# A Mamba-2 layer: the skip product with D moves from a ScalarE pass over the x tile into VectorE's sum

## The diff under test

ScalarE's pass `skip_term` is gone. The store of the x tile takes `xT` itself, once its SiLU is done, and the next SiLU of a tile into `xT` or `c_nx` waits for the stores so far; the waits on that store before writes to `cv` and `sg_out` go. VectorE's sum of `p_y` and the loaded tile becomes four operations, one for each 128 columns (two heads), each of which multiplies the loaded x by its column of D and adds `p_y`. The columns of D are kept for four half groups instead of two.

```diff
--- before.py
+++ after.py
@@ -142,7 +142,7 @@
         wo_lo = sb("wo_lo", [P, TH, DIM], F32R)
         acc = sb("acc", [P, C, DIM])
         tm = sb("tm", [P, 2, 3, C, HH])
-        d_par = sb("d_par", [P, 2, TH])
+        d_par = sb("d_par", [P, 4, TH])
         b_nx = sb("b_nx", [P, C, P])
         c_nx = sb("c_nx", [P, C, P])
         g_nx = sb("g_nx", [P, C, P])
@@ -210,7 +210,6 @@
         s_m = sem("s_m")
         s_xdt = sem("s_xdt")
         s_xdec = sem("s_xdec")
-        s_dx = sem("s_dx")
         s_dxst = sem("s_dxst")
         s_dpar = sem("s_dpar")
         s_est = sem("s_est")
@@ -454,7 +453,7 @@
             def store_x(t, src):
 
                 n = fixed((t.g * 2 + t.target) * (C * P * 2 * CH) + CH + t.i * P)
-                ge(sp, s_dx, t.x + 1)
+                ge(sp, s_silu, t.n + 1)
                 dst = at(sgx_d, n, [[2 * CH, P], [P * 2 * CH, C], [1, P]])
                 sp.dma_start(dst, src[:].rearrange("p (c l) -> p c l", c=C)).then_inc(s_dxst, 16)
 
@@ -538,12 +537,12 @@
             for t in first[EARLY + 4:]:
                 load_tile(t)
                 if first[t.T.base - 2].kind == "x":
-                    store_x(first[t.T.base - 2], sg_out)
+                    store_x(first[t.T.base - 2], xT)
             for t in tiles_of_unit(0, 0):
                 load_tile(t)
             for t in first[-2:]:
                 if t.kind == "x":
-                    store_x(t, sg_out)
+                    store_x(t, xT)
             store_gate(first[-1])
             for t in tiles_of_unit(0, 1):
                 load_tile(t)
@@ -562,7 +561,7 @@
                         load_seg(g, u + 2) if u + 2 < UNITS else load_seg(g + 1, u + 2 - UNITS)
                     load_gate(g, u)
                     for t in (x_before(g, u - 1) if u else [] if is_first(g) else x_before(g - 1, UNITS - 1)):
-                        store_x(t, cv)
+                        store_x(t, xT)
                     if u == 1:
                         load_half_group(g, 1)
                     if u == 2:
@@ -595,13 +594,11 @@
 
                 ge(pool, s_whi, t.T + 1)
                 ge(pool, s_taps, t.conv2.times(3))
-                if t.kind == "x":
-                    ge(pool, s_dx, t.x - 4)
                 pool.tensor_tensor(w_lo[:, t.slot].rearrange("p k n -> p (k n)"), w_raw[:, t.slot, 0:KD * P],
                                    w_hi[:, t.slot].rearrange("p k n -> p (k n)").bitcast(F32),
                                    ALU.subtract).then_inc(s_wlo, 1)
                 if t.kind == "x":
-                    pool.tensor_copy(d_par[:, t.target % 2, t.i:t.i + 1],
+                    pool.tensor_copy(d_par[:, (2 * t.g + t.target) % 4, t.i:t.i + 1],
                                      w_raw[:, t.slot, KD * P + 5:KD * P + 6]).then_inc(s_dpar, 1)
                 pool.tensor_copy(w_par[:, t.slot], w_raw[:, t.slot, KD * P:WROW]).then_inc(s_wpar, 1)
 
@@ -753,8 +750,6 @@
                 else:
                     if b == 0:
                         ge(act, s_sgst, t.n.times(16))
-                        if not t.target:
-                            ge(act, s_dxst, t.x.times(16))
                     act.activation(sg_out[:, cs], pa[:, b], ACT.Silu).then_inc(s_pa, 1)
 
             def tap0(t):
@@ -762,8 +757,6 @@
                 ge(act, s_wpar, t.T + 1)
                 ge(act, s_pa, t.T.times(2) + 2)
                 ge(act, s_silu, t.n)
-                if t.target:
-                    ge(act, s_dxst, t.x.times(16))
                 act.activation(cv[:], raw[:], ACT.Identity, scale=w_par[:, t.slot, 3:4],
                                bias=w_par[:, t.slot, 4:5]).then_inc(s_tap0, 1)
 
@@ -771,19 +764,11 @@
                 if t.conv:
                     ge(act, s_taps, (t.n + 1).times(3))
                     ge(act, s_xb, t.n.times(2))
+                    ge(act, s_dxst, t.x.times(16))
                     dst = c_nx[:].rearrange("p c l -> p (c l)") if t.kind == "C" else xT[:]
                     if t.kind == "C":
                         ge(act, s_bc, At(t.g, 5, 5 if t.target else 0))
                     act.activation(dst, cv[:], ACT.Silu).then_inc(s_silu, 1)
-
-            def skip_term(t, dst):
-
-                ge(act, s_dpar, t.x + 1)
-                ge(act, s_silu, t.n + 1)
-                if not t.target:
-                    ge(act, s_dxst, t.x.times(16))
-                act.activation(dst[:], xT[:], ACT.Copy,
-                               scale=d_par[:, t.target % 2, t.i:t.i + 1]).then_inc(s_dx, 1)
 
             def seg_exp(g, u):
                 g, u = (g + 1, 0) if u == UNITS else (g, u)
@@ -863,8 +848,6 @@
                 if t.conv:
                     act.wait_ge(s_part, 3)
                     silu(t)
-                    if t.kind == "x":
-                        skip_term(t, sg_out)
             act.preload_act_table(ACT.Exp)
             seg_exp(0, 0)
             act.preload_act_table(ACT.Silu)
@@ -912,8 +895,6 @@
                         split_wo(g, u // C)
                     if now and now[0].conv:
                         silu(now[0])
-                    for t in x_before(g, u):
-                        skip_term(t, cv)
                     if is_last(g) and u > C:
                         act.preload_act_table(ACT.Silu)
                         ffn_silu(u - C - 1)
@@ -1012,7 +993,13 @@
                 U = unit(g, u)
                 ge(dve, s_yd, U + 1)
                 ge(dve, s_sgld[u % 2], At(g, 128, 16 * (u // 2 + 1)))
-                dve.tensor_tensor(sgx_in[:, 1], p_y[:], sgx_in[:, 1], ALU.add).then_inc(s_y, 1)
+                h = 2 * g + u // C
+                ge(dve, s_dpar, TH * (h + 1))
+                for t in range(TH):
+                    ins = dve.scalar_tensor_tensor(out=sgx_in[:, 1, t], in0=sgx_in[:, 1, t],
+                                                   scalar=d_par[:, h % 4, t:t + 1], in1=p_y[:, t],
+                                                   op0=ALU.mult, op1=ALU.add)
+                ins.then_inc(s_y, 1)
 
             def next_state(g, u):
```

## The program it belongs to

```python
xn = _layernorm(x)                                  # x: (1, 1024, 512)
proj = xn @ in_proj_w.T                             # gate | x, B, C | dt
hBC = silu(causal_conv1d(hBC, conv_w, 4 taps) + conv_b)
x, Bm, Cm = split(hBC)                              # x: 128 heads of 64; 8 groups of B and C
D_residual = D[None, None, :, None] * x
# chunked scan, chunks of 128 rows:
Y_diag = einsum('bclsh,bcshp->bclhp', (C B^T) * exp(segment_sum(A dt)), x * dt)
Y_off  = einsum('bclhn,bchpn->bclhp', C, states) * exp(cumsum(A dt))
y = (Y_diag + Y_off) + D_residual
y = rmsnorm(y) * norm_w * silu(gate)
s = y @ out_proj_w.T
out = x_in + s * silu(ffn_with_lora(xn))
```

## The kernel as it stood

| | before |
|---|---|
| time, median of 3 (range) | 1892.52 us (1890.63 to 1893.08) |
| the profiled execution | 1890.77 us, span 1889.1 us |
| TensorE matmuls busy (PE) | 1756.0 us, 93% |
| VectorE busy (DVE) | 1401.6 us, 74% |
| ScalarE busy (ACT) | 1169.9 us, 62% |
| GpSimd busy (POOL) | 1249.1 us, 66% |
| mean granted TensorE clock, share of full | 0.97 |

### Profiler output for the unedited kernel

How to read it: one execution, slowest core, us unless ns; L and a number is a source line. 1 busy time by engine, 2 the same in 40 slices (tenths; PEclk the granted TensorE clock), 3 DMA queues, 4 the chain that set the end, 5 groups by cost and what they waited for, 6 DMA issues and landing times. The chain is left out here.

```text
span 1889.1 us, 29042 instructions
## 1 busy us (share of the span) xinstructions
PE 1756.0 (93%) x10246; PEld 1332.4 (71%) x10372; DVE 1401.6 (74%) x1590; ACT 1169.9 (62%) x1528; POOL 1249.1 (66%) x1238
## 2 busy tenths in 40 slices
PE   6788999999999999999998999999999999999895
PEld 4566777677776767767776777767777677767674
DVE  7767785977868776777859778687877778687654
ACT  4356665767566666656757666666766666666552
POOL 5327676677657776676767776577766777577563
PEclk9899999999999999999999999999999999999898
DMA  3335444444445444454354444444444543454331
GB/s 114 106 118 171 131 136 143 144 152 142 135 137 164 147 144 145 130 161 142 132 147 149 150 129 143 141 153 147 155 135 130 171 147 125 138 193 155 114 113 67
DMA packets 214867, 264.14 MB, mean 140 GB/s; under 512 B 17377, under 2 KB 153697, under 8 KB 214724
## 3 DMA queue, kind: packets, MB, share of 16 engines
q1 hardware_dynamic: 214724, 262.28, 44.6%
HBM read 190.01 MB, written 72.22 MB: 139 GB/s over the span
## 5 line engine op out<-in xcount | busy, mean ns | idle before, releaser
L1218 PE MATMUL pa<-xn_hi,w_hi 128*128 128x512 f32 x1160 | 499.4, 431 | 12.5 <-ACT sg_out L758 9.6
L1218 PE MATMUL pa<-xn_lo,w_hi 128*128 128x512 f32 x1160 | 466.9, 402 | 0.0
L1218 PE MATMUL pa<-xn_hi,w_lo 128*128 128x512 f32 x1160 | 466.1, 402 | 0.0
L958 DVE SCALAR_TENSOR_TENSOR cv<-raw,w_par,cv 128x1023 f32<-128x1023 f32 (+2 forms) x240 | 364.5, 1519 | 66.7 <-ACT cv L767 58.3
L600 POOL TENSOR_TENSOR w_lo<-w_raw,w_hi 128x512 fp32r<-128x512 f32 x144 | 206.4, 1434 | 232.9 <-issue 126.8
L647 POOL TENSOR_TENSOR yg_lo<-yg,yg_hi 128x512 fp32r<-128x512 f32 x128 | 206.7, 1615 | 185.5 <-ACT yg_hi L798 185.5
L1218 PEld LDWEIGHTS pa<-xn_hi,w_hi 128*128 128x128 f32 x1160 | 225.9, 195 | 63.2 <-issue 15.9
L1218 PEld LDWEIGHTS pa<-xn_hi,w_lo 128*128 128x128 f32 x1160 | 223.2, 192 | 54.6
L1218 PEld LDWEIGHTS pa<-xn_lo,w_hi 128*128 128x128 f32 x1160 | 224.6, 194 | 48.1 <-issue 0.2
L752 ACT ACTIVATE raw<-pa 128x512 f32<-128x512 f32 x160 | 93.1, 593 | 266.1 <-PE pa L1218 265.9
L623 POOL TENSOR_TENSOR xdt<-x_tm,tm 128x512 f32<-128x512 f32 x128 | 134.7, 1053 | 144.4 <-PE p_y L1273 90.2
(11 more groups left out here) (201 smaller groups left out, 3270.0 us busy)
## 6 DMA issues: line engine op xcount, KB each, us to landing
sgx_in<-sgx_d SPq DMA_DIRECT2D x128, 512.0 KB, 3.7
eb<-e_d SPq DMA_DIRECT2D x112, 512.0 KB, 4.2
w_raw<-w_in SPq DMA_DIRECT2D x145, 260.0 KB, 4.0
sgx_d<-sg_out SPq DMA_DIRECT2D x68, 512.0 KB, 5.6
sgx_d<-cv SPq DMA_DIRECT2D x60, 512.0 KB, 3.5
wo_raw<-w_out SPq DMA_DIRECT2D x16, 1032.0 KB, 6.0
acc<-hidden SPq DMA_DIRECT2D x4, 512.0 KB, 5.2
seg_r<-seg_d SPq DMA_DIRECT2D x128, 6.0 KB
```

The lines of the kernel that those rows point to most:

```text
L958: dve.scalar_tensor_tensor(out=cv[:, j:L], in0=raw[:, 0:L - j], scalar=w_par[:, t.slot, 3 - j:4 - j], in1=cv[:, j:L], op0=ALU.mult, op1=AL ...
L1218: ins = pe.matmul(out, a, b, start=first and i == 0, stop=last and i == n - 1)
```

## A guess before measuring

TensorE, busy for 93% of the span, was taken to bound the kernel. About 14 us for the four sums, less a 3 us credit for the stores, gave +11 us net: 1903.5 us, range 1890 to 1918.

## Timing with the edit

The kernel needs nearly the same time, 0.35% more.

| | before | after |
|---|---|---|
| median of 20 runs (range) | 1890.43 us (1882.69 to 1894.19) | 1895.72 us (1886.65 to 1904.36) |
| ratio, 95% interval | | 1.0035 [1.0022, 1.0048] |
| span of the profiled execution | 1889.1 us | 1894.0 us |

What follows compares the result with a forecast made beforehand.

Steps and rivals of the forecast that it cites:

- The sums cost about 14 us: VectorE's sum cut into four: paid where TensorE already waits for VectorE, 11.5 to 23 us, likely about 14 us.
- estimated 0.46 us more a unit: VectorE's sum in each of 128 units: four operations 1.16 us, one 0.692; 59 us of busy time in all.
- most units swallow it: Most of the sums' 59 us is swallowed, because VectorE idles before the sum and the clamp in most units.
- 25 waits times one sum or two: TensorE's 18 + 7 waits for VectorE's PSUM copies, each behind its unit's sum, partly the previous unit's: 11.5 to 23 us.
- The 74 us removed are hardly on the path: ScalarE's 64 products, about 1.15 us each, had slack, so removing them hardly shortens the path.
- I credit 3 us: Taking `cv` and the gate tile out of the x stores may shorten TensorE's 9.6 us of gate-tile waits by 3 us.
- The strongest way to the other side: Short VectorE operations overlap, cost little more than one; earlier ScalarE work and freed `cv` shorten double-tile waits: about 1884 us; faster 0.17.

## Looking back

### Why the prediction was right, by two misses that cancelled

The forecast was +11 us net, to 1903.5 us, from 14 us for the cut sums less 3 us for ScalarE. The measured time, 1895.72 us after 1890.43 (+0.35%), lies on that side and in the range. But both terms were far too small, and they had opposite signs: that the net came out near was luck. In what follows, a unit is one chunk's work, 16 to a group; its length is the time from its first matmul into `p_y` to the next unit's, a mean over groups 1 to 6.

**The main cause.** Two effects oppose each other, for the greater part on the same path: VectorE's gapless work ahead of the copy for which TensorE waits, in units 1 and 9 of each group, which split the output weights. The kernel before with only its sum cut into four took 1911.93 us, 22.6 us more (ratio 1.011 [1.0092, 1.0127]). The changed kernel with the sum left in one operation (and the product with D left out) took 1858.73 us, 30.6 us less than before (0.9838 [0.9819, 0.9856]). On that kernel the four sums cost 37.0 us (1895.72 less 1858.73), so the slower VectorE half ate the gain of the ScalarE half and 6 us more. Seen from the other side, with the four sums in place, ScalarE's half gave 16.2 us (1911.93 less 1895.72).

**"The sums cost about 14 us".** The size of one was right: estimated 0.46 us more a unit, measured 0.43. That most units swallow it was right too: thirteen of sixteen changed by 0.37 us together. The step that failed is the multiplication, 25 waits times one sum or two. In unit 9 the change lengthened the unit by 2.2 us (the four sums alone by 2.0), not by 0.46 to 0.92. Half of that is a longer wait for the copy `b_nx` (7.7 us in seven waits, 1.1 each), because other VectorE operations changed with the shift; the other half lies behind the wait, where the matmuls ran at a lower clock. VectorE from the sum of unit 8 to that copy in unit 9, in one group whose unit 9 grew from 15.40 to 18.25 us, before and then after (start us, us, engine, line):

```profile
458.48 0.69 DVE L1015 TENSOR_TENSOR sgx_in<-p_y,sgx_in 128x512 f32<-128x512 f32 x1 [0.34 <-PE p_y L1269]
459.20 0.83 DVE L1040 TENSOR_TENSOR yg<-sgx_in 128x512 f32<-128x512 f32 x1
...
467.68 3.92 DVE L1046 SCALAR_TENSOR_TENSOR wo_lo<-wo_raw,wo_hi 128x512 fp32r<-128x512 f32 x4
471.52 2.31 DVE L1007 TENSOR_TENSOR eb<-eb,c_cur 128x1024 f32<-128x1024 f32 x1
...
474.35 0.68 DVE L1015 TENSOR_TENSOR sgx_in<-p_y,sgx_in 128x512 f32<-128x512 f32 x1
475.06 0.69 DVE L1040 TENSOR_TENSOR yg<-sgx_in 128x512 f32<-128x512 f32 x1
...
476.27 0.68 DVE L974 COPY b_nx<-p_xb 128x512 f32<-128x512 f32 x1
```

```profile
454.81 1.12 DVE L999 SCALAR_TENSOR_TENSOR sgx_in<-sgx_in,d_par,p_y 128x128 f32<-128x128 f32 x4 [0.34 <-PE p_y L1256]
455.97 1.53 DVE L1027 TENSOR_TENSOR yg<-sgx_in 128x512 f32<-128x512 f32 x1
...
464.96 4.68 DVE L1033 SCALAR_TENSOR_TENSOR wo_lo<-wo_raw,wo_hi 128x512 fp32r<-128x512 f32 x4
469.56 1.21 DVE L988 TENSOR_TENSOR eb<-eb,c_cur 128x1024 f32<-128x1024 f32 x1
...
471.29 1.11 DVE L999 SCALAR_TENSOR_TENSOR sgx_in<-sgx_in,d_par,p_y 128x128 f32<-128x128 f32 x4
472.44 0.97 DVE L1027 TENSOR_TENSOR yg<-sgx_in 128x512 f32<-128x512 f32 x1
...
473.93 0.67 DVE L955 COPY b_nx<-p_xb 128x512 f32<-128x512 f32 x1
```

From the start of unit 8's sum to the start of the copy it is 17.79 us before (458.48 to 476.27) and 19.12 after (454.81 to 473.93). Of the 1.33 us more, the two sums' own time is 0.86. The rest is the balance of same operations of same sizes that took longer or shorter: the gate product `yg` of unit 8 went from 0.83 to 1.53 us and that of unit 9 from 0.69 to 0.97, the split of the output weights `wo_lo` from 3.92 to 4.68, the product `eb` from 2.31 down to 1.21, and some idle time went. TensorE's wait in this group grew by 1.30 us, from 2.49 to 3.79, and its mean granted clock over the unit fell from 1.00 to 0.91. In unit 1 of another group, the shift did the reverse: the `yg` just ahead of the copy fell from 1.55 us to 0.97, and TensorE's wait did not grow (4.62 before, 4.48 after).

The reason is GpSimd. Of the 128 `yg` of the kernel before, the 21 that start while no GpSimd operation runs took 0.69 us; all 52 that start during GpSimd's product `xdt` ended 0.55 us after it, and took 0.91 to 1.26 us. In the kernel with one sum, a `yg` that starts as a GpSimd subtraction ends took 0.72 us; with a ScalarE pass put back, the same `yg` starts 0.15 us after the subtraction does, takes 1.68 us and ends 0.55 us after it. The splits `wo_lo` that start during a GpSimd operation, before and after, ended 0.54 to 0.66 us behind it; the sum that reads `p_y` from PSUM kept 0.67 to 0.69 us all through the kernel before. The Trainium skill says in "SBUF — State Buffer", section "SBUF: two separate sides", that VectorE operations with two SBUF inputs and GpSimd operations take turns at one pair of ports where GpSimd reads SBUF, that whichever starts first holds it for its whole instruction, and that the other blocks. These rows agree with it.

**"The 74 us removed are hardly on the path; I credit 3 us".** This is the step that was most wrong: with the sum in one operation, the removal was worth 30.6 us. It was read from one wait, in unit 1, which ended on VectorE operations, with ScalarE's product over 8 us earlier. But it was not that unit's product that mattered. Once late in unit 15, VectorE runs on through unit 0 into unit 1 without a gap of more than about 0.1 us, so the delay is still there two units later. A ScalarE pass of 1.06 us put back in unit 14 alone, seven passes in all, raised the kernel with one sum and no product from 1858.73 to 1879.04 us and unit 1 from 17.26 to 19.67 us. In six of the seven groups it acted through a third engine: ScalarE's weight copy came later, GpSimd's subtraction of it then started 0.15 us ahead of VectorE's gate product, and that product took 1.68 us instead of 0.72. In the kernel before, the product with D acted otherwise to the same end: in unit 15 of each group VectorE waited 0.56 us or more for ScalarE's later exponentials, and its copy `g_cur`, which ran beside GpSimd's later subtraction, took 1.19 us instead of 0.68. Either way VectorE is 1.0 us late there, and TensorE's wait in unit 1 is 4.5 to 4.6 us instead of 2.8. With the pass back for all 64 x tiles, and no store or wait restored, the time was 1886.48 us. So 27.8 of the 30.6 us were ScalarE's time and not its tiles or stores.

The 3 us were credited for taking the tiles `cv` and the gate tile `sg_out` out of the stores, out of 9.6 us of TensorE's waits on the gate tile. Those waits did go, but where most of them lay, in unit 13 (5.8 us), it was not for the stores: with ScalarE's pass back and no store restored, unit 13 took 18.32 us, beside 18.47 in the kernel before and 17.44 in the changed one. In unit 13 the product stood between the SiLU of the x tile and the gate tile that TensorE's next projection needs. ScalarE in one group's unit 13 and TensorE's wait, before:

```profile
538.56 1.06 ACT L777 ACTIVATE xT<-cv 128x1024 f32<-128x1024 f32 x1 [2.14 <-DVE cv L958]
539.72 1.15 ACT L785 ACTIVATE cv<-xT,d_par 128x1024 f32<-128x1024 f32 x1
540.77 1.06 ACT L758 ACTIVATE sg_out<-pa 128x512 f32<-128x512 f32 x2
```

```profile
541.49 0.47 PE L1218 MATMUL pa<-xn_hi,w_hi 128*128 128x512 f32 x1 [0.83 <-ACT sg_out L758]
```

and ScalarE after; TensorE's wait there is gone:

```profile
538.14 1.06 ACT L771 ACTIVATE xT<-cv 128x1024 f32<-128x1024 f32 x1 [2.36 <-DVE cv L939]
539.11 0.58 ACT L753 ACTIVATE sg_out<-pa 128x512 f32<-128x512 f32 x1
```

That alone is 1.03 us in each group but the last, and the first unit begins 4.9 us earlier, so even there 3 us was too little a credit.

**"The strongest way to the other side".** It named short operations that overlap and cost little more than one, and a ScalarE that starts earlier, for 1884 us. The second half of that was real and larger than said. Of the first, the overlap is there and the low cost is not: the four sums, 0.34 us each, start 0.26 us apart, but still take 0.43 us more than one. The Trainium skill gives in "VectorE: DVE Perf Modes", section "The TRN2 errata — SBUF-src ops pay a fixed extra latency per instruction", (N+151)/0.96 ns for a float32 addition of N columns; an estimate from it for 128 columns is 291 ns, and the measured operation, with a column of D as its scalar, took 342, so the measurement decides.

**What stays open.** The two halves are not additive: the four sums cost 22.6 us on the kernel before and 37.0 us without ScalarE's product. Unit 1 took 19.67 us before, 19.91 with four sums alone, 17.26 with the product gone alone, 19.73 with both: either of the two delays is enough to lose its 2.4 us. The rows show the collisions with GpSimd that shift, but no run took them away, so what they cost in all is not shown. What TensorE's clock costs is shown only as its busy time, and not by a run. Nor were the sums of units 15, 0 and 1 tried one by one.

### What to carry to other kernels

A wait that ends on one engine is not that engine's alone: follow that engine back through its gapless stretch, over units if need be, to the last operation that really waited, and ask there what the removed work would have moved. Price an added operation only where such a stretch ends at the bottleneck, and do not take its own length for the price: here two sums of 0.43 us more made a wait 1.1 us longer and a unit 2.2, as other operations on the stretch stretched too and TensorE's clock fell behind the wait. When two effects of a change have opposite signs, time each half alone: here +22.6 and -30.6 us hid behind a net of 5 to 7.

### What the runs showed of the hardware that was not expected

- A VectorE product of two SBUF tensors, 128x512 in float32, took 0.69 us undisturbed and 1.40 to 1.68 us in rows above where a GpSimd operation had started before it. With 0.43 us more in each sum, such collisions on the stretch behind it moved in either direction: one `yg` went from 0.69 to 0.97 us, another from 1.55 to 0.97.
- After TensorE waits of 2.79 and 4.47 us the granted clock was 0.72 and 0.56 over the next 6 us, matmuls of 512 columns taking 0.63 us at 1.2 GHz instead of 0.39 at 2.4. With more such matmuls, TensorE was 14.3 us more busy in the changed kernel than in the one with a single sum.
- The wait alone does not set the clock: in the kernel before, after the same wait of 2.49 us, unit 9 took 15.40 us at a mean granted clock of 1.00 in one group and 16.73 us at 0.90 in another. What made the difference is not shown.
